# Attention products in smaller tiles, new engine orders, fewer split pairs, and query rows shifted through DRAM

### What does this kernel compute?

```python
def ffn(x):                                    # x: 256 tokens x 128 per batch element
    tidx, tw = route(x)                        # sigmoid router, 64 experts, 4 of 8 groups, top 8
    combine = zeros(T, 64).at[rows, tidx].add(tw)
    routed = sum(combine[:, e:e+1] * (relu(x @ up_w[e])**2 @ down_w[e]) for e in range(64))   # 128 -> 64 -> 128
    return routed + relu(x @ shared_up_w)**2 @ shared_down_w                                   # 128 -> 256 -> 128

def attn(x):                                   # 16 heads of 8
    h = layernorm(x) * ln_w + ln_b
    q, k, v = heads(h @ w_q), heads(h @ w_k), heads(h @ w_v)
    q, k = rope(q), rope(k)
    qk = einsum('bhkd,bhqd->bhkq', q, k) * 8 ** -0.5
    t = 1 + qk + 0.5 * qk * qk                 # Taylor softmax
    return (t / t.sum(-1, keepdims=True)) @ v @ w_o

x = x + 0.5 * ffn(layernorm(x))
x = x + attn(layernorm(x))
x = x + 0.5 * ffn(layernorm(x))
```

### What does the change do?

The state product is made in four column tiles of 32 instead of two of 64, so that each quarter of the output rows gets 32 value columns and one of ones. The output product is made in tiles of 64 rows and 64 columns instead of 64 rows and 128 columns, with the same 72 columns streamed. The four shuffles of a unit are gone: the sync engine's queue writes the rotated queries twice into DRAM, a head's 8 rows followed by the same 8, and one transfer reads them back at four shifts. 23 pairs are split instead of 27, 13 of them with the low part on VectorE instead of 17, and 10 on GpSimd as before. All orders are written anew.

```diff
-SPLIT = each("20 23 27 30-32 34 38-39 41 44-49 51-57 59-62")
-LOW_POOL = each("20 23 27 31-32 34 38-39 41 45")
+SPLIT = each("17 26 34 36 39-40 43 45-51 53 55-62")
+LOW_POOL = each("17 26 34 36 40 43 46 49-50 55")
...
 PE_SIDE = {
...
-    41: "tables:0 ccT:1", 44: "hT:0", 45: "kv:0", 46: "q:0", 52: "state:0.0 state:0.1", 55: "outp:0",
...
-    84: "state:1.0 state:1.1", 88: "outp:1", 90: "atT:1", 91: "y:1", 96: "xT:3", 98: "router:3", 110: "ccT:3",
...
+    38: "out:0 tables:0 ccT:1", 43: "hT:0", 44: "kv:0 q:0", 51: "state:0", 54: "outp:0", 56: "atT:0", 57: "y:0",
+    62: "xT:2", 63: "router:2", 71: "out:1", 73: "ccT:2", 77: "hT:1", 79: "q:1", 82: "kv:1", 88: "state:1",
+    89: "outp:1", 91: "atT:1", 92: "y:1", 97: "xT:3", 98: "router:3", 110: "ccT:3", 115: "out:2", 134: "join:0",
 }
...
 DVE_SIDE = {
...
-    19: "k:0 q:0 kf:0", 22: "qf:0.0", 23: "qf:0.1 state:0.1 state:0.0", 29: "at:0",
...
-    39: "k:1 kf:1 q:1 qf:1.0 state:1.1 qf:1.1 state:1.0", 44: "at:1", 47: "x2:1 norm:3 scale:3.0 scale:3.1",
...
+    20: "downlow:2 q:0 k:0 kf:0", 22: "downlow:3 state:0.0 qf:0 state:0.1", 27: "at:0",
...
+    33: "route:2.2 route:2.3 route:2.4 route:2.5 xo:1 anorm:1.0 anorm:1.1 anorm:1.2", 37: "q:1", 38: "k:1 kf:1",
+    41: "qf:1 state:1.0 state:1.1", 45: "at:1", 48: "x2:1 norm:3 scale:3.0 scale:3.1", 50: "split:3",
...
+QUARTERS, QC = 4, D // 4
...
-        va = sb("va", [P, CB, BS, HALVES, HC + 1])
+        va = sb("va", [P, CB, BS, QUARTERS, QC + 1])
+        rows_twice = nc.dram_tensor("rows_twice", (CB, HEADS, 2, HD, T), F32)
...
-                for d in range(1, ND):
-                    i = ve.stream_shuffle(later_q[:, d - 1], qr[:, u], [p // HD * HD + (p + d) % HD for p in range(32)])
-                i.then_inc(A["shuffled"], 1)
...
+        def sp_shift_queries(sp, u):
+            sp.wait_ge(A["qrot"], u + 1)
+            for again in range(2):
+                sp.dma_start(rows_twice[u, :, again], qr[:, u]).then_inc(A["rows"], 16)
+            sp.wait_ge(A["rows"], 16 * 2 * (u + 1))
+            if u:
+                sp.wait_ge(A["qf_a"], u)
+            shifted = bass.AP(rows_twice, (u * HEADS * 2 * HD + 1) * T,
+                              [[2 * HD * T, HEADS], [T, HD], [T, ND - 1], [1, T]])
+            sp.dma_start(later_q[:], shifted).then_inc(A["shuffled"], 16)
+
+        def dve_a_query_features(dve, u):
+
+            dve.wait_ge(A["shuffled"], 16 * (u + 1))
+            if u:
+                dve.wait_ge(A["outp"], u)
+            nc.vector.tensor_tensor(qf[:, 1:ND], later_q[:], bc(qr[:, u], 1, [P, ND - 1, T]), ALU.mult)\
+                .then_inc(A["qf_a"], 1)
...
+                        for j in range(QUARTERS):
+                            own_heads = slice(j * QC, (j + 1) * QC)
+                            i = nc.tensor.matmul(ST[half][own_heads, k], kf[:, STATE[half * (NF // 2) + k], s, own_heads],
+                                                 va[:, u, s, j], start=(s == 0), stop=(s == BS - 1))
...
-                        lhs = qf[own_heads, f, at_s] if f < ND else qr[own_heads, u, at_s]
-                        i = nc.tensor.matmul(OUT[:, j, s], lhs, rmat[own_heads, k], start=(k == 0), stop=(k == NF - 1))
+                        for at_t in range(0, P, P // 2):
+                            i = nc.tensor.matmul(OUT[at_t:at_t + P // 2, j, s],
+                                                 queries[own_heads, s * P + at_t:s * P + at_t + P // 2],
+                                                 rmat[own_heads, k], start=(k == 0), stop=(k == NF - 1))
```

More of the change, by code:

```diff
@@ L56, in each @@
     return tuple(steps)
-SPLIT = each("20 23 27 30-32 34 38-39 41 44-49 51-57 59-62")
-LOW_POOL = each("20 23 27 31-32 34 38-39 41 45")
+SPLIT = each("17 26 34 36 39-40 43 45-51 53 55-62")
+LOW_POOL = each("17 26 34 36 40 43 46 49-50 55")
 PE_MAIN = (
-    "uuuuuuuuuuduuddduududdududddduddddduuuuuuuuuduuduuduuuddddddddddduuududduuuuuuuddddudduuuuuddddd"
-    "dduuuduudduuuuuduuududddduuudddddddddddd"
+    "uuuuuuuuuuuuddddudduduuduuddddddddduuuuuuduuuduudduddudududdddududdudduuuuuuuuuduuddduduuudddddd"
+    "ddduuuuuuuuddduuuuuudddduduudddddddddddd"
 )
 PE_SIDE = {
[5 rows of a table removed]
[4 rows of a table added]
 }
 ACT_MAIN = (
-    "rrssrsrrsrrsssrrrsssrrssrrrsrsrsssrsrrrsrrsrrrsrrrsshssrrhrrsssssshssrhshhrrrsrsshrrrrrsssrssshh"
-    "rsrrrshsshsrhrrsshshhhrsrrshrrsssrrrssrrrhhhshrhhrsrssshhhhssrrrsss"
+    "rrsrssrrsrrsrrrsrssrsssrsrrrrsssssrshrrsrsrrsrrrsrrsssssrrsshrrrssssrrssrhrssrrrsrrsrrsshrrssshr"
+    "hrssshrrhshhssrshhhrrrrsrsrhsssrrrrsrshshsssrhrrshhhhhrshssrrss"
 )
 ACT_SIDE = {
[5 rows of a table removed]
[6 rows of a table added]
 }
-DVE_MAIN = "wwwwwwwwwwwwwwwwwwwwwwwwwwwwwwwlwwwwwwwwwwwwwlwlwwwlllwlwwwwwwlllllwlwwwlwlllwwwww"
+DVE_MAIN = "wwwwwwwwwwwwwwwwwwwwwwwwwwwwwwwwwwwwwwlwwwwwwwwlwlwwlwwwwlwwlwwwwllllwlllwwwww"
 DVE_SIDE = {
[10 rows of a table removed]
[8 rows of a table added]
 }
@@ L324, in build @@
               "k_act", "kf", "sq",
-              "kf_set", "shuffled", "qf_a", "qf_b", "state_a", "state", "rmat_a", "rmat", "outp", "rz",
+              "kf_set", "rows", "shuffled", "qf_a", "qf_b", "state_a", "state", "rmat_a", "rmat", "outp", "rz",
               "at", "atTp", "atT", "yp", "x2"]}
@@ L350, in build @@
         V = SIDE[3][:, 0:BS * D].rearrange("p (s d) -> p s d", s=BS)
-        ST = [SIDE[2 + k][:, 0:NF // 2 * (HC + 1)].rearrange("p (f w) -> p f w", w=HC + 1) for k in range(2)]
+        ST = [SIDE[2 + k][:, 0:NF // 2 * (QC + 1)].rearrange("p (f w) -> p f w", w=QC + 1) for k in range(2)]
         OUT = banks[:, 4:4 + HALVES, 0:BS * VW].rearrange("p j (s w) -> p j s w", s=BS)
@@ L812, in act_a_values @@
             act.wait_ge(A["vp"], u + 1)
-            nc.scalar.activation(va[:, u, :, :, 0:HC], V.rearrange("p s (j d) -> p s j d", j=HALVES), ACT.Copy).then_inc(A["v"], 1)
+            nc.scalar.activation(va[:, u, :, :, 0:QC], V.rearrange("p s (j d) -> p s j d", j=QUARTERS), ACT.Copy).then_inc(A["v"], 1)
         def act_a_keys(act, u):
@@ L866, in act_a_constant, with pe_a_state @@
                 .then_inc(A["qf_b"], 1)
[L868 to L882, removed]
+        def pe_a_state(pe, u):
+            pe.wait_ge(A["k_act"], u + 1)
+            pe.wait_ge(A["kf"], u + 1)
+            pe.wait_ge(A["v"], u + 1)
+            pe.wait_ge(A["k_read"], u + 1)
+            pe.wait_ge(ones_ready, 1)
+            for half in range(2):
+                for k in range(NF // 2):
+                    for s in range(BS):
+                        for j in range(QUARTERS):
+                            own_heads = slice(j * QC, (j + 1) * QC)
+                            i = nc.tensor.matmul(ST[half][own_heads, k], kf[:, STATE[half * (NF // 2) + k], s, own_heads],
+                                                 va[:, u, s, j], start=(s == 0), stop=(s == BS - 1))
+                i.then_inc(A["state_a" if half == 0 else "state"], 1)
         def dve_a_state(dve, u, half):
@@ L890, in dve_a_state @@
             kept = rmat[:, half * n:(half + 1) * n]
-            ve.tensor_tensor(kept[:, :, 0:HC], ST[half][:, :, 0:HC], bc(mask[:, 0:HC], 1, [P, n, HC]), ALU.mult)
-            ve.tensor_tensor(kept[:, :, HC:VW], ST[half][:, :, HC:HC + 1].to_broadcast([P, n, VW - HC]),
+            quarters = lambda ap: ap.rearrange("p f (j d) -> p f j d", d=QC)
+            ve.tensor_tensor(quarters(kept[:, :, 0:HC]), bc(ST[half][:, :, 0:QC], 2, [P, n, HC // QC, QC]),
+                             quarters(bc(mask[:, 0:HC], 1, [P, n, HC])), ALU.mult)
+            ve.tensor_tensor(kept[:, :, HC:VW], ST[half][:, :, QC:QC + 1].to_broadcast([P, n, VW - HC]),
                              bc(mask[:, HC:VW], 1, [P, n, VW - HC]), ALU.mult)\
@@ L903, in pe_a_out @@
             for s in range(BS):
-                at_s = slice(s * P, (s + 1) * P)
                 for k, f in enumerate(STATE):
+                    queries = qf[:, f] if f < ND else qr[:, u]
                     for j in range(HALVES):
                         own_heads = slice(j * HC, (j + 1) * HC)
-                        lhs = qf[own_heads, f, at_s] if f < ND else qr[own_heads, u, at_s]
-                        i = nc.tensor.matmul(OUT[:, j, s], lhs, rmat[own_heads, k], start=(k == 0), stop=(k == NF - 1))
+                        for at_t in range(0, P, P // 2):
+                            i = nc.tensor.matmul(OUT[at_t:at_t + P // 2, j, s],
+                                                 queries[own_heads, s * P + at_t:s * P + at_t + P // 2],
+                                                 rmat[own_heads, k], start=(k == 0), stop=(k == NF - 1))
             i.then_inc(A["outp"], 1)
@@ L1031, in _ @@
             sp.dma_start(attn_b[:], attn_in).then_inc(load_of["attn"], 16)
+            for u in range(CB):
+                sp_shift_queries(sp, u)
             sp.wait_ge(S["xo"], CB + 1)
@@ L1092, in _ @@
             own = Own(pool, pool_own)
-            nc.gpsimd.memset(va[:, :, :, :, HC:HC + 1], 1.0)
```

(5 more changed lines are left out.)

### Where does the old version spend its time?

One profiled execution on the slowest core, in us unless ns is written; L12 is line 12 of the kernel. 1 busy time (PEld: TensorE's weight loads), 2 busy tenths in 40 slices (PEclk: granted clock), 3 DMA queues, 4 the chain that ended last, 5 costly groups with the idle time before them and its releaser, 6 DMA issues.

```text
span 135.7 us, 2998 instructions; the slowest of 8 cores (135.3 to 135.7 us)
## 1 busy us (share of the span) xinstructions
PE 131.5 (97%) x1026; PEld 123.1 (91%) x1026; DVE 118.5 (87%) x409; ACT 109.6 (81%) x216; POOL 21.6 (16%) x43
## 2 busy tenths in 40 slices
PE   6999999999999999899999999999999999999993
PEld 6987879999899999799899999998999999999992
DVE  0588879999998999999899889999889998999761
ACT  4159999999989699994568899549968998999940
POOL 1007700000170002501215300431230000000000
PEclk9999999999999999999999999999999999999999
DMA  3899981000000000000000000000000000000002
GB/s 109 188 274 300 355 285 60 0 0 2 0 5 0 2 0 0 5 0 0 5 0 0 0 2 5 0 0 7 0 0 0 7 0 0 0 0 5 0 0 77
DMA packets 2462, 5.75 MB, mean 42 GB/s; under 512 B 272, under 2 KB 1296, under 8 KB 2448
## 3 DMA queue, kind: packets, MB, share of 16 engines
q1 hardware_dynamic: 2304, 5.37, 12.8%
q10 hardware_dynamic: 144, 0.20, 0.4%
HBM read 5.31 MB, written 0.26 MB: 41 GB/s over the span
## 4 chain that ended last, share of the span: by engine, by line
PE 63%; DVE 20%; ACT 10%; issue 5%; DVEq 0%; ACTq 0%
PE banks L509 18%; PE banks L419 7%; PE banks L421 6%; PE banks L420 6%; PE banks L909 4%; ACT r L428 4%; DVE r L445 4%; PE banks L504 4%; PE banks L506 3%; PE banks L505 3%; PE banks L1156 3%; ACT r L433 3%; PE banks L512 3%; DVE later_q L854 2%; DVE up_raw L836 2%
## 5 line engine op out<-in xcount | busy, mean ns | idle before, releaser
L445 DVE TENSOR_TENSOR r<-r,root 128x512 f32<-128x512 f32 x64 | 41.4, 692 | 2.5 <-ACT r L433 1.3
L433 ACT ACTIVATE r<-r 128x512 f32<-128x512 f32 x68 | 40.2, 638 | 0.1
L428 ACT ACTIVATE r<-banks 128x512 f32<-128x512 f32 x68 | 38.5, 603 | 1.8 <-PE banks L421 1.3
L509 PE MATMUL banks<-r,down_raw 128*128 128x256 f32 x144 | 34.9, 382 | 0.2 <-DVE r L445 0.2
L419 PE MATMUL banks<-xT_hi,up_hi 128*128 128x256 f32 x112 | 34.8, 310 | 0.0
L421 PE MATMUL banks<-xT_hi,up_lo 128*128 128x256 f32 x112 | 31.6, 282 | 0.0
L420 PE MATMUL banks<-xT_lo,up_hi 128*128 128x256 f32 x112 | 31.6, 282 | 0.0
L509 PEld LDWEIGHTS banks<-r,down_raw 128*128 128x128 f32 x144 | 25.8, 190 | 3.4 <-DVE r L445 0.6
L419 PEld LDWEIGHTS banks<-xT_hi,up_hi 128*128 128x128 f32 x112 | 21.3, 190 | 0.5
L420 PEld LDWEIGHTS banks<-xT_lo,up_hi 128*128 128x128 f32 x112 | 21.3, 190 | 0.3
L421 PEld LDWEIGHTS banks<-xT_hi,up_lo 128*128 128x128 f32 x112 | 21.3, 190 | 0.0
(11 more groups left out here) (167 smaller groups left out, 176.3 us busy)
## 6 DMA issues: line engine op xcount, KB each, us to landing
up_raw<-up_w SPq DMA_DIRECT2D x2, 640.0 KB, 10.4
down_raw<-down_w SPq DMA_DIRECT2D x2, 640.0 KB, 13.7
up_raw<-up_w SPq DMA_DIRECT2D x1, 512.0 KB, 7.0
down_raw<-down_w SPq DMA_DIRECT2D x1, 512.0 KB, 12.1
attn_b<-attn_in SPq DMA_DIRECT2D x1, 294.0 KB, 14.2
up_raw<-up_w SPq DMA_DIRECT2D x1, 256.0 KB, 3.3
down_raw<-down_w SPq DMA_DIRECT2D x1, 256.0 KB, 11.4
later_b<-later_in SPq DMA_DIRECT2D x1, 216.5 KB, 7.5
```

The source lines that it names most:

```text
L428: nc.scalar.activation(r[:, n % NR], H[n % NH], ACT.Relu).then_inc(S["relu"], 1)
L433: nc.scalar.activation(r[:, n % NR], r[:, n % NR], ACT.Square, scale=0.5 if p == 0 and q else 1.0)\
L445: nc.vector.tensor_tensor(r[:, n % NR], r[:, n % NR], weights, ALU.mult).then_inc(S["weighted"], 1)
L509: i = nc.tensor.matmul(ACC, down_raw[:, c], r[:, n % NR, k], start=c == 0, stop=c == PAIR * last - 1)
```

### What were the times without the change?

| quantity | before |
|---|---|
| median of 3 runs | 137.59 us (137.52 to 154.95) |
| the profiled execution: its time, its span | 137.5 us, 135.7 us |
| TensorE busy | 131.5 us, 97%, 1026 matmul instructions |
| TensorE weight loads busy | 123.1 us, 91% |
| VectorE busy | 118.5 us, 87% |
| ScalarE busy | 109.6 us, 81% |
| GpSimd busy | 21.6 us, 16% |
| granted TensorE clock, core by core | 0.999 to 1.0 |

### What did the forecast say?

TensorE, busy 97%, was taken to set the pace around the attention products. 137.6 - 1.6 (tiles) + 0.6 (fewer splits) - 1.0 (VectorE's relief) = 135.6, taken as 135.9 us because new orders may trade waits; range 133.6 to 138.2.

### Did it help?

The edit cost 4.6% of the run time.

The changed kernel is slower: 1.0458 times the time of the kernel before (95% interval 1.0326 to 1.0590), 144.52 us as the median of 7 runs. Five of the seven runs of the kernel before (median 154.97 us) and two of the changed kernel's, the profiled one of 144.52 us among them, count as disturbed (one die slower than the other, or the run far above the fastest), so the ratio compares the others alone, with 137.5 us before.

The account below looks back on a forecast made before the run.

Parts of the forecast that it names:

- the way of two stores and one read: Shift of the rotated queries through DRAM: some 5 us long, hidden behind the keys' work and several weighings, no wait counted.
- The small tiles: State and output products on TensorE: no gain in the first, 0.8 us less per unit in the second, 1.6 in all.
- VectorE's relief of 5.7 us: VectorE loses 3.0 us of shuffles and four low parts of 0.685 us; 1 us of that counted as gain.
- the four splits fewer: Four whole pairs in place of split ones on TensorE: 4 x 0.14 = 0.6 us more.
- The way named as the strongest to a slower time: Small products at a floor and late shifted rows: 142.0 us at worst, 139 with VectorE's relief; slower by over 2% 0.11.
- a floor of 29 ns for small products: On TensorE, about 29 ns an instruction: each state product 2.8 us instead of 1.4, the output product gains nothing.
- rows late by 2 us in the second attention: Shifted query rows land late by 2 us in the second unit; 1.0 us counted in the 142.0 us sum.

### Why was the prediction wrong?

The forecast was 135.9 us (133.6 to 138.2), a little faster; the measured time was 144.5 us.

**The main cause: the shifted query rows came back from DRAM too late.** The prediction put the way of two stores and one read at some 5 us and counted no wait, as the new orders put other work between. On the slowest core it took 9.7 us in the first attention and 7.8 in the second: both stores of 128 KB had landed 3.0 us after the first was issued, and only then was the 512 KB read issued, which took 6.6 and 4.8 us. The orders covered the first part well (VectorE had other work for 5.7 and 5.5 us, so 5 us would have been hidden) and then VectorE waited for 4.0 and 2.3 us, ScalarE behind it, and TensorE was idle for 4.3 and 2.2 us. With the four shuffles put back on VectorE and all else of the change kept, the ratio to the kernel before was 1.0043 instead of 1.0416 (on two chips, each beside the kernel before), a difference of 0.037 x 137.9 = 5.1 us; with the wait alone taken away and the transfers kept, which leaves the four shifted features out of the computation, it was 1.0037. The step that failed is a mis-sized term: the way through DRAM, put at 5 us and so at no wait, took 7.8 to 9.7 us. I scaled from a store to DRAM of 1.8 us and didn't add up that the read can't be issued until the stores have landed, and that it is of four times as many bytes. The profile before had both sizes, the larger one from the loads of the weights at the start, where other transfers ran beside it:

```profile
up_raw<-up_w SPq DMA_DIRECT2D x1, 512.0 KB, 7.0
...
out<-x SPq DMA_DIRECT2D x1, 128.0 KB, 1.8
```

Whether it was the eight cores reading at nearly the same time that stretched the reads was not tested.

The Trainium skill, "DMA: Bandwidth & Descriptors", in "Anatomy of one DMA — SWDGE (gpsimd) path", fits a transfer as a fixed 2.0 us plus its bytes at 436 GB/s, on another path of issue than the one here. An estimate from that page is 2.3 us for 128 KB, with which the trace's 2.4 agrees, and 3.2 us for 512 KB, where the trace has 4.2 to 6.6 us on the eight cores, and the measurement decides.

**A consequence that the prediction didn't see: the clock.** It costed TensorE's idle time as waiting alone. In the first wait the granted clock of the slowest core fell to half, 1.2 GHz, and the output product took 3.16 us instead of 1.73; behind the second wait it fell again. TensorE worked at half the clock for about 5.4 us and 3.4 us behind the two waits, work that takes half as long at full clock, so I estimate that the clock cost this core 4.4 us, beside the 6.5 us for which TensorE was idle. In one execution cores spanned 136.7 us at clock 1.000, 137.5 at 0.988 and 142.7 at 0.964; TensorE was idle for 4.5 us on the first of these and for 6.5 on the last, so a difference of 2 us in waiting became one of 6 us at the end. When TensorE was given 20 and 10 products that nobody reads in these waits, the clock stayed at 0.999 to 1.000 on all eight cores in all four runs, so the idle time is what brings the clock down. The time was 142.7 us against 144.2 (ratios to the kernel before 1.0348 and 1.0416, whose intervals overlap), so what the filling gains in all is not clear of noise. The Trainium skill, "TensorE: Matmul & The Clock Gate", in "What's actually happening", has an idle array fall to 1.2 GHz and a busy one go back to 2.4; the trace agrees, with 0.50 granted from the last microsecond of the idle time on, and 1.00 again some 6 us after the products had started.

**The small tiles: right on the engine, wrong on the end.** The prediction took 1.6 us off TensorE. It expected nothing of the state product, whose instructions it put at 15 ns; they came 10 ns apart, and their group lasted 1.06 us instead of 1.62. The output product, put at 2.1 us, took 1.73 at full clock instead of 2.90. That makes some 3.5 us in the two attentions, twice what was forecast. The Trainium skill, "TensorE: Matmul & The Clock Gate", in "Part 3: Packing small matmuls — row/col tiling", says that tiles at different places of the array work concurrently; the trace agrees, as 96 instructions of 33 columns came 10 ns apart where 48 of 65 columns had come 29 ns apart. But the sum took a saving on TensorE for a saving of the whole. With the small tiles alone the kernel took 140.51 us against 139.54 (ratio 1.0063), and TensorE's waits for the other engines grew from 0.7 to 2.5 us. In its profiled execution six of the eight cores ended 0.2 to 0.4 us earlier than the kernel before does on average, and two 1.4 us later, by a longer stretch behind the last product. A TensorE that is 97% busy was the bound only by a hair: VectorE, ScalarE and GpSimd came in just in time.

**VectorE's relief of 5.7 us, taken as 1 us, and the four splits fewer, taken as 0.6 us of cost:** neither was measured alone. With the relief in full and no wait (transfers kept, the shifted features left out) the kernel was still at 1.0037. But there TensorE stood still for 0.8 to 2.5 us a core within its output products, and a core's span without these stops is some 2 us below that of the kernel before (135.2 to 135.5 us against 137.6 on one die, 134.8 to 135.1 against 137.0 on the other). So, by this estimate, the rest of the change is worth about the 2.0 us that the prediction had summed for it (1.6 - 0.6 + 1.0). The sum came near by luck, as the tiles saved TensorE 3.5 us and not 1.6, and the tiles alone brought only 0.2 to 0.4 us on most cores.

**The way named as the strongest to a slower time** was a floor of 29 ns for small products and rows late by 2 us in the second attention. The floor isn't there (10 and 18 ns were seen); the lateness was, in both attentions and on every core (VectorE waited 3.5 to 6.5 us for the rows, and the sum had counted 1.0 us for them), and it should have had more than 11 chances in 100. That the measured 144.5 us lies above even the 142.0 us of this way is due to longer waits and the clock, not to the floor.

What stays open is how the gain of the rest divides between the tiles, the orders, the splits and VectorE's relief, and why TensorE stops within the output products when the transfers run beside them.

### What carries over to other kernels?

Before a way through DRAM replaces work on an engine, add its parts in series: issue, the landing of the store, then the read, each at the size and the number of cores that this kernel has, and compare the sum with the work that the order puts between; here 5.5 to 5.7 us of cover met 7.8 to 9.7 us. A wait that leaves TensorE idle for a few microseconds can cost more than its length: here the granted clock fell to half behind it on seven of the eight cores. And where three engines are over 80% busy, as here, look for what a saving on the busiest meets next: of some 3.5 us, 1.8 became waits for the others.

### What did the runs show of the hardware that I had not expected?

- The same program on eight cores got its shifted rows back after 4.2 us on one core and 6.6 us on another, in the same attention of the same execution.
- Whether idle time costs the clock isn't a matter of its length alone: TensorE was idle for 2.1 and 2.4 us on core 7 and kept clock 1.000, while core 3 with 1.9 and 1.8 us fell to a mean of 0.988. On core 2 the clock was still full when the second output product began at 98.50 us, and fell to half about 1.2 us into it.
- Instructions of the output product in 64x64 tiles came 1.73 us / 96 = 18 ns apart, in 64x128 tiles 60 ns.
- While a transfer of 512 KB was under way or had just ended, TensorE stood still for 0.3 to 1.3 us within the 96 instructions of an output product, waiting for nothing that the profile shows.
